# A graph-attention layer: probabilities turned by block transposes and a DMA round trip instead of by TensorE

## The diff under test

The six TensorE transposes of a step, their PSUM tile and ScalarE's copy out of it go. VectorE transposes 32x32 blocks of the normalised probabilities within SBUF; four DMAs write them to a DRAM scratch tensor, so that block rows and block columns change places, and one DMA reads them back as `pT`. Context and output projection of a graph come one step later (`LAG_C = 2`), and the leads of the earlier stages grow by one. The context's high part is copied by ScalarE instead of VectorE. The tiles get two PSUM banks, V one and the output projection one; every step has the same order of work on each engine.

```diff
@@ -34,11 +34,12 @@
 P = 128
 RING = 8
 GROUP = 4
-LEAD_M = 11
-LEAD_N = 9
-LEAD_H = 8
+LEAD_M = 12
+LEAD_N = 10
+LEAD_H = 9
 LEAD_V = 1
-LEAD_X = 4
+LEAD_X = 5
+LAG_C = 2
 NORM_EPS = 1e-5
 MASKED = 9000000000000000.0
 
@@ -53,6 +54,8 @@
     O_RING = 4
     V_RING = 4
     N_RING = 4
+    Q = 4
+    W = P // Q
     TILES = 2 * C
 
     SHARE = [[0], [1, 2], [3, 4], [5]]
@@ -67,7 +70,7 @@
     LOOPS = (B - LEAD_M - FIRST) // RING
     SPLIT_AT = (START + 5, START + 6, START + 7, START + 10)
     ZERO_AT = START + 7
-    AFTER, END = FIRST + RING * LOOPS, B + 1
+    AFTER, END = FIRST + RING * LOOPS, B + LAG_C
 
     with ExitStack() as ctx:
         def sb(name, shape, dt=F32):
@@ -105,13 +108,18 @@
         inv_sum = sb("inv_sum", [P, NH])
 
 
-        pieces = (V_RING * H, NH * P, NH * P, NH * P, 2 * NH * P)
+        pieces = (V_RING * H, 2 * NH * P, NH * P, 2 * NH * P)
         shared = sb("shared", [P, sum(pieces)])
         w_raw = shared[:, 0:4 * C * H].rearrange("p (w c n) -> p w c n", w=4, c=C)
-        views = [shared[:, sum(pieces[:i]):sum(pieces[:i + 1])] for i in range(5)]
+        views = [shared[:, sum(pieces[:i]):sum(pieces[:i + 1])] for i in range(4)]
         v_rows = views[0].rearrange("p (r n) -> p r n", r=V_RING)
-        neg_scores, probs, probs_n = [v.rearrange("p (h n) -> p h n", h=NH) for v in views[1:4]]
-        pT = views[4].rearrange("p (r h n) -> p r h n", r=2, h=NH)
+
+        probs = views[1].rearrange("p (r h n) -> p r h n", r=2, h=NH)
+
+        blocks = views[2]
+
+        pT = views[3].rearrange("p (r i h n) -> p r i h n", r=2, i=Q, h=NH)
+        turned = nc.dram_tensor("turned", (2, Q, W, Q, NH * W), F32, kind="Internal").ap()
         cT_hi = sb("cT_hi", [P, 2, C, P], F32R)
         cT_lo = sb("cT_lo", [P, 2, C, P], F32R)
         out_rows = sb("out_rows", [P, O_RING, H])
@@ -123,13 +131,11 @@
 
 
         ps_sc = [psum(f"ps_sc{i}", [P, 512]) for i in range(2)]
-        ps_pT = psum("ps_pT", [P, 2, 512])
         ps_ctx = psum("ps_ctx", [P, 512])
         ps_hT = psum("ps_hT", [P, 512])
-
         ps_v = psum("ps_v", [P, 512])
-
-        ps_qk = psum("ps_qk", [P, 512])
+        ps_qk = [psum(f"ps_qk{i}", [P, 512]) for i in range(2)]
+        ps_out = psum("ps_out", [P, 512])
 
 
         w_loaded = [sem(f"w_loaded{i}") for i in range(4)]
...
@@ -213,28 +220,18 @@
 
         def group_tiles(it, s):
 
-            g = s // GROUP + 1
+            g = (s + 1) // GROUP + 1
             if isinstance(it, int) and not 0 <= g < B // GROUP:
                 return []
-            return [(t, it * (2 * TILES) + (g * TILES + t)) for t in SHARE[s % GROUP]]
+            return [(t, it * (2 * TILES) + (g * TILES + t)) for t in SHARE[(s + 1) % GROUP]]
 
         def hT_bank(it, s):
 
-            return ps_ctx if isinstance(it, int) and s < LEAD_H and s % 2 else ps_hT
-
-        def filled(it, s):
-
-
-            return len(group_tiles(it, s)) > 0
-
-        def tile_bank(it, s, place):
-
-
-            if isinstance(it, int) and s == -3:
-                return ps_sc[place]
-            if isinstance(it, int) and s == -2:
-                return ps_pT[:, place, :]
-            return (ps_qk, ps_v)[place]
+            return ps_ctx if isinstance(it, int) and s < RING and s % 2 else ps_hT
+
+        def tile_bank(t):
+
+            return ps_qk[t % 2]
 
         def k_rows(e):
 
...
@@ -319,6 +303,23 @@
                 wait(sp, out_ready, count(it, s, plus=1))
                 sp.dma_start(out[bass.ds(here, 1), :, :].rearrange("b p n -> (b p) n"), out_rows[:, s % O_RING, :]).then_inc(out_stored[s % O_RING], 16)
 
+
+            def turn(it, s):
+
+                if not inside(it, s):
+                    return
+                r = s % 2
+                read, made, out_there = [held(sp, v) for v in (count(it, s, plus=-1), count(it, s, plus=1),
+                                                               lap(it, s, 2) * (16 * Q))]
+                wait(sp, ctx_ready, read)
+                sp.sem_inc(sp_passed)
+                wait(sp, blocks_ready, made)
+                for i in range(Q):
+                    sp.dma_start(turned[r, :, :, i, :].rearrange("j a n -> a j n"),
+                                 blocks[i * W:(i + 1) * W, :].rearrange("a (j n) -> a j n", j=Q)).then_inc(turned_out[r], 16)
+                wait(sp, turned_out[r], out_there)
+                sp.dma_start(pT[:, r, :, :, :].rearrange("p i h n -> p (i h n)"),
+                             turned[r].rearrange("j a i n -> (j a) (i n)")).then_inc(pT_loaded[r], 16)
 
             for s in range(GROUP):
                 load_x(0, s)
@@ -337,18 +338,24 @@
             load_w(W_F)
             for s in range(LEAD_ADJ):
                 load_adj(0, s)
-            for s in range(RING, LEAD):
+            for s in range(RING, LEAD - LAG_C):
                 load_x(0, s)
+            for s in range(LEAD_T):
+                turn(0, s)
+                if s < LAG_C:
+                    load_x(0, s + LEAD - LAG_C)
             loops = (B - LEAD) // RING
             with sp.Fori(0, loops) as it:
                 for s in range(RING):
                     store(it, s)
                     load_x(it, s + LEAD)
                     load_adj(it, s + LEAD_ADJ)
+                    turn(it, s + LEAD_T)
             for s in range(RING * loops, B):
                 store(0, s)
                 load_x(0, s + LEAD)
                 load_adj(0, s + LEAD_ADJ)
+                turn(0, s + LEAD_T)
             for i in range(O_RING):
                 sp.wait_ge(out_stored[i], 16 * (B // O_RING))
 
@@ -395,11 +402,10 @@
             def normalise(it, s):
                 if not inside(it, s):
                     return
-                wait(pool, pT_ready, count(it, s))
                 wait(pool, inv_ready, count(it, s, plus=1))
                 pool.sem_inc(pool_passed)
                 for h in range(NH):
-                    last = pool.tensor_scalar(probs_n[:, h, :], probs[:, h, :], inv_sum[:, h:h + 1], 1.0,
+                    last = pool.tensor_scalar(probs[:, s % 2, h, :], probs[:, s % 2, h, :], inv_sum[:, h:h + 1], 1.0,
                                               ALU.mult, ALU.mult)
                 last.then_inc(probs_ready, 1)
 
@@ -430,10 +436,9 @@
             def exps(it, s):
                 if not inside(it, s):
                     return
-                wait(act, probs_ready, count(it, s))
                 for h in range(NH):
                     wait(act, masked, count(it, s, NH, h + 1))
-                    last = act.activation(probs[:, h, :], neg_scores[:, h, :], ACT.Exp,
+                    last = act.activation(probs[:, s % 2, h, :], probs[:, s % 2, h, :], ACT.Exp,
                                           bias=neg_max[:, h:h + 1], scale=-1.0, accum_out=row_sum[:, h:h + 1])
                 last.then_inc(exp_done, 1)
 
@@ -446,31 +451,29 @@
 
             def drain_qk(it, s):
 
-                for place, (t, number) in enumerate(group_tiles(it, s)):
+                for t, number in group_tiles(it, s):
                     if isinstance(it, int) and number == 0:
                         act.wait_ge(b_loaded, 64)
                     wait(act, qk_ready, number + 1)
                     kind, c = TILE[t]
                     for rows, to in tile_parts(it, s, t, HI):
-                        act.activation(to, tile_bank(it, s, place)[rows, :].rearrange("p (j n) -> p j n", j=GROUP),
+                        act.activation(to, tile_bank(t)[rows, :].rearrange("p (j n) -> p j n", j=GROUP),
                                        ACT.Identity, bias=bias_qk[rows, kind * C + c:kind * C + c + 1]).then_inc(qk_hi_ready, 1)
 
-            def drain_pT(it, s):
-                if not inside(it, s):
-                    return
-                wait(act, pT_ready, count(it, s, plus=1))
-                act.activation(pT[:, s % 2, :, :].rearrange("p (b h) n -> p b (h n)", b=2), ps_pT[:, :, 0:HALF * P],
-                               ACT.Copy).then_inc(pT_drained, 1)
+            def ctx_to_hi(it, s):
+                if not inside(it, s):
+                    return
+                r = s % 2
+                wait(act, proj_ready, count(it, s, plus=-1))
+                wait(act, ctx_ready, count(it, s, plus=1))
+                act.activation(cT_hi[:, r, :, :].rearrange("p c n -> p (c n)"), ps_ctx[:, 0:H], ACT.Copy).then_inc(cT_hi_ready, 1)
 
             def step(it, s):
-                if filled(it, s - 1):
-                    exps(it, s)
+                exps(it, s)
+                ctx_to_hi(it, s - LAG_C)
                 layer_norm(it, s + LEAD_N)
                 drain_qk(it, s)
                 hT_to_hi(it, s + LEAD_H)
-                if not filled(it, s):
-                    exps(it, s + 1)
-                drain_pT(it, s)
                 if isinstance(it, int) and s in SPLIT_AT:
 
                     i = SPLIT_AT.index(s)
@@ -517,11 +520,11 @@
                     return
```

(105 more changed lines are left out.)

## What the kernel has to compute

```python
h = jnp.maximum(_layernorm(x, axis=-1), 0.0)
q = _heads(h @ Wq + bq)
k = _heads(h @ Wk + bk)
v = _heads(h @ Wv + bv)
scores = jnp.einsum('bhqd,bhkd->bhqk', q, k) / np.sqrt(64)
bias = jnp.where(adj, 0.0, -9e15)[:, None]
probs = softmax(scores + bias, axis=-1)
ctx = jnp.einsum('bhqk,bhkd->bhqd', probs, v)
ctx = ctx.transpose(0, 2, 1, 3).reshape(B, S, H)
x = x + ctx @ Wf + bf
```

## The kernel as it stood

| | before |
|---|---|
| time, median of 3 runs | 1235.18 us (1234.29 to 1235.66) |
| profiled execution | one execution of its own, span 1232.4 us |
| its chain of waits | PE 95% |
| TensorE matmul (PE) | 1208.4 us, 98% |
| TensorE weight load (PEld) | 1057.9 us, 86% |
| VectorE (DVE) | 842.2 us, 68% |
| ScalarE (ACT) | 759.1 us, 62% |
| GpSimd (POOL) | 542.8 us, 44% |
| DMA, mean over the span | 45 GB/s; the data queue takes 14.1% of 16 engines |

### Its profile

The page is one execution under the profiler, slowest core; times in us unless marked ns, Lnnn a source line. Parts: engine busy times, 40 slices in busy tenths (PEclk is TensorE's granted clock), DMA queues, the critical chain, the costliest instruction groups (busy, mean ns, idle before and its releaser), DMA issues.

```text
span 1232.4 us, 28007 instructions
## 1 busy us (share of the span) xinstructions
PE 1208.4 (98%) x7872; PEld 1057.9 (86%) x7872; DVE 842.2 (68%) x2982; ACT 759.1 (62%) x2216; POOL 542.8 (44%) x1287
## 2 busy tenths in 40 slices
PE   6899999999999999999999999999999999999997
PEld 5788888888888888888888888888888888888886
DVE  7677666667766766766676667677667666666663
ACT  8566666666666666665666656666566666666643
POOL 5544444444444454445444444444444444454332
PEclk9999999999999999999999999999999999999999
DMA  5111111111111111111111111111111111111000
GB/s 158 36 46 48 41 40 50 44 38 53 40 40 40 53 38 40 48 45 40 38 53 40 40 43 51 38 49 45 40 40 46 46 40 42 52 41 33 29 20 33
DMA packets 44186, 55.51 MB, mean 45 GB/s; under 512 B 5504, under 2 KB 44160, under 8 KB 44160
## 3 DMA queue, kind: packets, MB, share of 16 engines
q1 hardware_dynamic: 44160, 55.20, 14.1%
HBM read 30.02 MB, written 25.17 MB: 45 GB/s over the span
## 4 chain that ended last, share of the span: by engine, by line
PE 95%; DVE 1%; issue 0%; ACT 0%; POOL 0%; DVEq 0%; ACTq 0%; POOLq 0%
PE ps_v L494 34%; PE ps_qk L494 32%; PE ps_sc L511 11%; PE ps_ctx L523 8%; PE ps_pT L602 7%; PE ps_hT L535 3%; DVE shared L658 0%; DVE cT_lo L669 0%; DVE cT_hi L667 0%; ACT shared L436 0%; POOL shared L402 0%; ACT shared L462 0%; DVE k_parts L692 0%; ACT k_parts L455 0%; DVE out_rows L711 0%
## 5 line engine op out<-in xcount | busy, mean ns | idle before, releaser
L436 ACT ACTIVATE shared<-shared,neg_max 128x128 f32<-128x128 f32 x768 | 298.2, 389 | 102.9 <-DVE neg_max L658 97.1
L371 POOL TENSOR_TENSOR rstd<-var_eps,minus_half 128x1 f32<-128x1 f32 x128 | 75.3, 588 | 569.5 <-DVE var_eps L648 569.5
L402 POOL TENSOR_SCALAR shared<-shared,inv_sum 128x128 f32<-128x128 f32 x768 | 269.4, 371 | 59.0 <-DVE inv_sum L677 53.1
L658 DVE CUSTOM_DVE_ANT_0 shared<-ps_sc,mask 128x128 f32<-128x128 f32 x768 | 172.5, 287 | 74.3 <-issue 72.9
L462 ACT ACTIVATE shared<-ps_pT 128x768 f32<-128x768 f32 x128 | 104.0, 813 | 115.1 <-PE ps_pT L602 115.1
L511 PE MATMUL ps_sc<-k_parts,q_parts 128*128 128x256 f32 x1152 | 169.0, 291 | 3.6 <-DVE k_parts L692 1.9
L494 PE MATMUL ps_qk<-hT_hi,w_hi 128*128 128x512 f32 x378 | 162.9, 431 | 2.8 <-DVE hT_lo L683 2.8
L494 PE MATMUL ps_qk<-hT_lo,w_hi 128*128 128x512 f32 x378 | 151.9, 402 | 0.0
L511 PEld LDWEIGHTS ps_sc<-k_parts,q_parts 128*128 128x128 f32 x1152 | 145.0, 190 | 6.8 <-issue 2.1
L692 DVE SCALAR_TENSOR_TENSOR k_parts<-ps_v,bias_qk,k_parts 64x512 fp32r<-64x512 f32 x124 | 93.1, 751 | 84.1 <-ACT k_parts L455 83.2
L494 PE MATMUL ps_qk<-hT_hi,w_lo 128*128 128x512 f32 x378 | 150.3, 398 | 0.0
(11 more groups left out here) (81 smaller groups left out, 2499.2 us busy)
## 6 DMA issues: line engine op xcount, KB each, us to landing
x_in<-in_x_dram SPq DMA_DIRECT2D x128, 192.0 KB, 2.4
out_dram<-out_rows SPq DMA_DIRECT2D x128, 192.0 KB, 1.9
adj_in<-in_adj_dram SPq DMA_DIRECT2D x32, 64.0 KB, 2.0
shared<-in_L_gnn_Wq_dram SPq DMA_DIRECT2D x1, 576.0 KB, 5.7
shared<-in_L_gnn_Wk_dram SPq DMA_DIRECT2D x1, 576.0 KB, 7.2
shared<-in_L_gnn_Wv_dram SPq DMA_DIRECT2D x1, 576.0 KB, 6.9
shared<-in_L_gnn_Wf_dram SPq DMA_DIRECT2D x1, 576.0 KB, 7.8
bv_rows<-in_L_gnn_bv_dram SPq DMA_DIRECT2D x1, 192.0 KB, 6.5
```

Of the source, the lines that this page charges most:

```text
L371: pool.tensor_tensor(rstd[:, r, :], var_eps[:, r, :], minus_half[:], ALU.pow).then_inc(rstd_done, 1)
L402: last = pool.tensor_scalar(probs_n[:, h, :], probs[:, h, :], inv_sum[:, h:h + 1], 1.0, ALU.mult, ALU.mult)
L436: last = act.activation(probs[:, h, :], neg_scores[:, h, :], ACT.Exp, bias=neg_max[:, h:h + 1], scale=-1.0, accum_out=row_sum[:, h:h + 1])
L658: dve.tensor_tensor_reduce(neg_scores[:, h, :], head_scores(h), mask[:, s % 2, :], -ROOT, 3.0e38, ALU.add, ALU.min, neg_max[:, h:h + 1]).t ...
```

## On the chip

The edit saved 4.5% of the run time.

The kernel takes 1179.89 us (median of 4 runs, 1178.83 to 1180.85) against 1235.42 us before (1234.29 to 1238.55): a ratio of 0.9549, 95% interval 0.9535 to 0.9563, or 55.5 us less. The prediction said 1219 us, with a range from 1188.

A forecast was written before the change was run, and what follows sets the result against it. The prediction took TensorE to bound the kernel (busy 98% of the span, 95% of the chain of waits). Its terms: 1235 - 71 + 37 + 18 = 1219 us, range 1188 to 1262.

The forecast's parts named there:

- The way: Whole kernel: the change was predicted to make it faster, with chances 0.60 faster, 0.08 within 0.2% and 0.32 slower.
- the start and the end: First and last steps: a slower start and a DMA trip standing open once at the end, 18 us for both.
- What the removal is worth: Six transposes off TensorE: each step loses 0.57 us, over some 124 steady steps 71 us.
- VectorE's price: Block transpose of 768 columns on VectorE, ahead of residual and masking: 1.0 us, masking about 1.2 us later against TensorE.
- one slack: One-tile steps, cT_lo ahead of the output projection: 0.2 us slack, so TensorE waits some 0.6 us in each, 37 us.
- The 0.3: Context's copy on ScalarE: wins about 0.3 us back of the lateness of cT_lo.
- The 0.20: Slack read in a single one-tile step: cT_lo ended at 601.98, the output projection started at 602.18.
- The two waits: TensorE's waits in the two one-tile steps of four: some 0.6 us in each, 0.3 a step on average.
- The round trip: DMA out and back: 6 to 7 us against some 10 us from the second step of lag, hidden in steady steps.
- The way to slower: Block transpose taking 2 us instead of 1: another 1 us of wait in half the steps, over 60 us, about 1280 us.

## Looking back

### Why the prediction was wrong

The way was right, the size was not: 1219 us were forecast and 1179.9 measured. TensorE bounds the kernel before and after, and the main cause of the 55.5 us is that its six transposes are gone from every step. Left out of the kernel before, with nothing in their place, they took 64.6 us off (1171.7 us against 1236.4 beside it).

The steps differ in kind. Of four, two take two tiles of the projection of queries and keys, one takes a single Q tile (the Q step) and one a single K tile (the K step). Four steps with no wait at all take 34.74 us, against 37.49 before: 2.75 x 31 groups = 85 us. The change gives 18 us of that back as TensorE's waits (0.59 us in four steps), and 11.5 us at the start and the end.

- **What the removal is worth was put at 71 us; together with the earlier tiles it is 85.** The term was 0.57 us in each of 124 steps, read from the start of the transposes to the start of the scores. Left out alone, the transposes shortened the Q step by 0.67 us, the two-tile steps by 0.58 and 0.65, and the K step by nothing. The missing tenth lay behind the row that was read: the scores up to the next step took 1.07 us instead of 1.15. Their first weight load began 0.03 us ahead of the first product behind the transposes, and 0.16 ahead behind the output projection. The chain of waits before, with 7% of 1232.4 us on the transposes, gives 86 us: right for the change, and 21 too much for the removal alone.
- **VectorE's price was right.** The block transpose was put at 1.0 us and took 0.979. Masking was to come 1.2 us later against TensorE (its own terms, 1.0 less 0.47 of idle plus 0.57, make 1.10), and came 1.12 later in the K step and 0.92 in the Q step (1.46 after the step's start instead of 0.34, and 1.27 instead of 0.35). The Trainium skill states in "Vector Engine (DVE) Microarchitecture Reference", section 3.8, that the transposing front-end keeps up one element per cycle and lane; the trace agrees within 0.03 us: subtractions of 384 and 1152 columns took 0.55 and 1.349 us, 1.04 ns a column, and on that pace 768 columns take 0.95.
- **The step that failed most: one slack was taken for every one-tile step.** The output projection needs the context's low part, cT_lo. A slack of 0.2 us was read there; with masking late and 0.3 us won back by the copy on ScalarE, TensorE was to wait 0.6 us in each one-tile step, 37 us in all. It waited 0.39 us in the K step and 0.20 in the Q step, 18 us. The 0.3 was right: from masking to the end of cT_lo it took 4.01 us before, 3.71 after, and 4.00 with the copy back on VectorE. The slack was not. cT_lo had ended 0.57 us ahead of the projection; when TensorE has to wait for it, the projection starts 0.14 behind it, so 0.43 us could be used up. In the K step cT_lo came 0.82 us later, and 0.82 less 0.43 is the 0.39.
- **The 0.20 belonged to one step in eight.** It was read in a Q step in which VectorE stood idle for 0.35 us ahead of V's drain, as it does each time it goes back to the start of the program's loop of eight steps. In the other Q steps the slack was 0.57 too. After the change that idle stands in a two-tile step, where cT_lo ends 2.26 us ahead of the projection, and costs nothing.
- **The two waits were taken for independent.** The wait in the K step brings masking closer in the Q step behind it: it comes 0.92 us later there instead of 1.12, and 0.92 less 0.30 and 0.43 is 0.19. With the context's copy put back on VectorE the K step grew by 0.30 us, the Q step shrank by 0.12 to 0.18, and the time rose by 7 us only.
- **Two parts of the change were not weighed at all.** The tiles are dealt out one step earlier. Before, the last K tile's drain ended 0.14 us ahead of the new group's scores, so removing the transposes alone wins nothing in the K step (8.41 us with them and 8.42 without, TensorE idle for 17.5 us in 32 waits over the run). With the tiles dealt as before, the change is 7.9 us slower. And the output projection has a PSUM bank of its own. Before, TensorE showed no idle time for that to remove (busy for 860.0 of 860 us in the middle of the run), but a late VectorE needs it: with the output projection in V's bank the kernel took 1351.7 us, slower than before the change, with some 129 us of TensorE's waits for the residual. The kernel before shared its banks in another way, and what that sharing would cost here was not measured.
- **The round trip is hidden, as forecast.** Four steps take 35.34 us without it and 35.33 with it. At the start and the end 18 us were forecast and 11.5 came. The profiled runs show 3.2 us more up to the fifth graph's masking and 1.5 more from the last masking to the end; the rest lies in between, among it the last two steps, which have no tiles and take 6.9 us instead of 6.4 and 6.3.
- **The way to slower was real.** A transpose of 2 us was to add some 60 us; turning the blocks twice added 69. VectorE is busy for 76% of the span, but each one-tile step grew by the whole 1.0 us of the second transpose: none of the rest is usable there ahead of the output projection.

The Trainium skill, "VectorE: DVE Perf Modes", section "Rules for kernel authors", sends a 128x128 transpose to TensorE where PSUM will do as the destination. Here the measurement goes the other way: TensorE set the length of the steps, and getting rid of the transposes was worth 2.75 us in four steps to it, while VectorE's later work gave 0.59 back.

### What to carry to other kernels

When an engine bounds every step, work moved off it counts at its full share of the chain of waits, but only in the steps in which nothing else is due at the same place: look for what would end the wait next in each kind of step. Lateness on another engine becomes waiting only past the slack of that very step. So read the slack in each kind of step, and in several rounds of the loop, and not in the one at hand; and remember that one wait pays for part of the next. Ask of every shared buffer whether the engine that is now later still frees it in time; a bank of its own can be worth nothing before a change and carry it afterwards.

### What the runs showed of the hardware

The round trip takes the data queue from 14.8% to 47.8% of the DMA engines. With it `x` lands in 3.2 us and the output in 3.4, without it in 2.4 and 1.9, yet four steady steps took 35.33 us with the trip and 35.34 without. VectorE stands idle for 0.35 to 0.41 us each time it goes back to the start of the loop of eight steps, 13 times in a run, before the change and after it. The scores' first weight load starts late behind TensorE's transposes: 0.03 us ahead of its product in most steps, against 0.16 behind the output projection, also in the kernel before without the transposes. Why is not shown. The rows of before and of after:

```profile
614.76 1.13 PEld L511 LDWEIGHTS ps_sc<-k_parts,q_parts 128*128 128x128 f32 x9
```

```profile
603.73 1.19 PEld L514 LDWEIGHTS ps_sc<-k_parts,q_parts 128*128 128x128 f32 x9
603.89 1.23 PE L514 MATMUL ps_sc<-k_parts,q_parts 128*128 128x256 f32 x9
```
